# Attention block with key blocks of 128 consecutive keys: g by way of a scratch tensor, squares transposed from contiguous columns

**Trace summary.** The page is one execution under the profiler, slowest core; times in us unless marked ns, Lnnn a source line. Parts: engine busy times, 40 slices in busy tenths (PEclk is TensorE's granted clock), DMA queues, the critical chain, the costliest instruction groups (busy, mean ns, idle before and its releaser), DMA issues.

```text
span 1452.9 us, 26049 instructions
## 1 busy us (share of the span) xinstructions
PE 1385.7 (95%) x8496; PEld 1342.1 (92%) x8496; DVE 1167.9 (80%) x3439; ACT 993.4 (68%) x2888; POOL 712.1 (49%) x1123
## 2 busy tenths in 40 slices
PE   7899999999999999999999999999999999999997
PEld 7799998999899998999989999999999999998996
DVE  5867898778987788777888778887788877888885
ACT  3666767667676777676767667676667766677675
POOL 3455545554545545555465544655446554463333
PEclk9899999999999999999999999999999999999999
DMA  3232223422233222322332223223332333222321
GB/s 96 63 113 77 66 57 85 121 66 68 66 101 95 66 75 70 108 77 68 83 82 86 79 74 88 77 79 85 80 85 66 88 90 81 81 57 78 85 62 59
DMA packets 78119, 115.68 MB, mean 80 GB/s; under 512 B 15264, under 2 KB 53408, under 8 KB 77984
## 3 DMA queue, kind: packets, MB, share of 16 engines
q1 hardware_dynamic: 63968, 94.69, 25.0%
q10 hardware_dynamic: 14016, 19.34, 3.7%
HBM read 38.47 MB, written 18.87 MB: 39 GB/s over the span
## 4 chain that ended last, share of the span: by engine, by line
PE 56%; DVE 40%; issue 1%; SPq 1%; DMA 1%; ACT 0%; POOL 0%; DVEq 0%; ACTq 0%
DVE prob L683 14%; DVE quads L714 13%; PE ps_t L501 8%; PE ps_s L384 8%; PE ps_s L382 7%; PE ps_s L383 7%; DVE pt_lo L705 7%; PE ps_y L382 6%; PE ps_y L384 6%; PE ps_y L383 6%; PE ps_s L390 4%; DVE y_lo L696 3%; DVE phi_hi L673 1%; PE ps_o L433 1%; SPq L254 1%
## 5 line engine op out<-in xcount | busy, mean ns | idle before, releaser
L354 POOL TENSOR_TENSOR pt_lo<-prob,pt_hi 128x128 fp32r<-128x128 f32 x864 | 398.3, 466 | 569.8 <-ACT pt_hi L635 569.6
L683 DVE TENSOR_SCALAR_CACHE_REDUCE prob<-ps_s 128x384 f32<-128x384 f32 x864 | 456.8, 549 | 161.1 <-PE ps_s L384 116.0
L630 ACT ACTIVATE pt_hi<-ps_t 128x256 fp32r<-128x256 f32 x864 | 331.8, 384 | 344.2 <-PE ps_t L501 342.8
L569 ACT ACTIVATE prob<-prob,neg_max 128x768 f32<-128x768 f32 x432 | 404.2, 936 | 52.3 <-DVE neg_max L688 52.3
L705 DVE TENSOR_TENSOR pt_lo<-ps_t,pt_hi 128x256 fp32r<-128x256 f32 x864 | 355.7, 415 | 44.8 <-ACT pt_hi L630 44.4
L501 PE MATMUL ps_t<-ident,prob 128*128 128x128 f32 x1728 | 345.1, 281 | 37.5 <-DVE pt_lo L705 37.5
L501 PEld LDWEIGHTS ps_t<-ident,prob 128*128 128x128 f32 x1728 | 317.3, 199 | 57.3 <-DVE pt_lo L705 56.1
L382 PE MATMUL ps_y<-pt_hi,g_hi 128*128 128x384 f32 x864 | 364.8, 422 | 2.9 <-ACT y_t L575 2.8
L382 PE MATMUL ps_s<-phi_hi,th_hi 128*128 128x384 f32 x864 | 301.7, 349 | 3.8 <-DVE prob L683 3.2
L384 PE MATMUL ps_s<-phi_hi,th_lo 128*128 128x384 f32 x864 | 294.3, 341 | 0.0
L384 PE MATMUL ps_y<-pt_hi,g_lo 128*128 128x384 f32 x864 | 293.5, 340 | 0.0
(11 more groups left out here) (88 smaller groups left out, 1451.0 us busy)
## 6 DMA issues: line engine op xcount, KB each, us to landing
prob<-quads SPq DMA_DIRECT2D x768, 72.0 KB, 2.0
xc<-x SPq DMA_DIRECT2D x48, 384.0 KB, 3.8
res<-x SPq DMA_DIRECT2D x48, 384.0 KB, 3.3
out<-res ACTq DMA_DIRECT2D x47, 384.0 KB, 2.8
out<-res ACTq DMA_DIRECT2D x2, 192.0 KB, 1.9
b_row<-b ACTq DMA_DIRECT2D x1, 192.0 KB, 7.4
w<-w1t ACTq DMA_DIRECT2D x1, 128.0 KB, 4.4
wf<-w2t SPq DMA_DIRECT2D x1, 128.0 KB, 4.2
```

The costliest lines, as they stand in the source:

```text
L354: nc.gpsimd.tensor_tensor(pt0(pt_lo, slot), turned_block(s, key), pt0(pt_hi, slot).bitcast(F32), ALU.subtract).then_inc(lo0_ready, 1)
L569: nc.scalar.activation(prob[:, s % 2, q, cols], prob[:, s % 2, q, cols], ACT.Exp, bias=neg_max[:, s % 2, q:q + 1], accum_out=part_sum[:, s ...
L630: nc.scalar.activation(pt_hi[:, slot, MID:COLS], ps_t[:, t % SLOTS, 0:COLS - MID], ACT.Copy).then_inc(hi_ready, 1)
L683: nc.vector.tensor_scalar(prob[:, s % 2, q, part * UNIT:(part + 1) * UNIT], ps_s[:, u % SLOTS, 0:UNIT], 1.0, None, ALU.mult, ALU.max, accu ...
```

**Old kernel.**

- time, median of 3 runs: 1453.92 us
- time of the profiled execution / its span: 1454.7 us / 1452.9 us
- busy: PE, PEld, DVE, ACT, POOL: 95%, 92%, 80%, 68%, 49% of the span
- chain that ended last: PE, DVE: 56%, 40%
- VectorE transposes of squares (L714): 192, 240.2 us in all
- TensorE transposes (L501): 1728, 345.1 us busy
- moves of squares (L254): 768 DMAs of 72 KB
- wait of ScalarE for the moved squares: 6.6 us in all

**Reference program.**

```python
x_theta = conv1x1(x, w1, b1)                    # 256 -> 128 channels
x_phi = conv1x1(x, w2, b2)
x_g = conv1x1(x, w3, b3)
x_g = x_g.reshape(B, -1, C_MID)                 # (B, 2304, 128)
x_theta = x_theta.reshape(B, -1, C_MID)
x_phi = x_phi.reshape(B, C_MID, -1)
att = softmax(einsum('bnc,bcm->bnm', x_theta, x_phi), axis=-1)
y = einsum('bnm,bmc->bnc', att, x_g).reshape(B, C_MID, H, W)
return x + conv1x1(y, w4, b4)
```

**Patch.** Key block t becomes the keys 128 t to 128 t + 127. TensorE's transposes read 128 contiguous columns. `g` no longer has a key block's rows on the partitions, so each staged chunk of it is written to a scratch tensor in device memory and the whole of it is read back by rows of `x_g`, one DMA an image (2304 pieces of 512 bytes). The 32x32 squares are transposed in three spans of 768 contiguous columns (ticks 7, 9 and 11) instead of four quarters of 576 strided ones, and the squares of each span are moved by 16 DMAs of 24 KB, 48 a step.

```diff
+    SPAN = BLOCKS // PARTS
+    SPAN_COLS = SPAN * QUAD
+    TURN_AT = {7: 0, 9: 1, 11: 2}
+    MOVES = PARTS * QUADS * QUADS
...
-            return prob[:, s % 2, 0, :].rearrange("p (r t a) -> p r t a", r=QUADS, t=BLOCKS)[:, :, t, :]
+            span = prob[:, s % 2, 0, (t // SPAN) * PART:(t // SPAN + 1) * PART]
+            return span.rearrange("p (r t a) -> p r t a", r=QUADS, t=SPAN)[:, :, t % SPAN, :]
...
-                for k in range(QUADS):
-                    sp.wait_ge(quad_turned, QUADS * steps_before + k + 1)
-                    for r, b in [(k, b) for b in range(k + 1)] + [(r, k) for r in range(k)]:
-                        sp.dma_start(prob[b * QUAD:(b + 1) * QUAD, s % 2, 0, r * QUAD_COLS:(r + 1) * QUAD_COLS],
-                                     quads[r * QUAD:(r + 1) * QUAD, b, :, :].rearrange("p t a -> p (t a)")
-                                     ).then_inc(block_moved, 16)
+                for k in range(PARTS):
+                    sp.wait_ge(span_turned, PARTS * steps_before + k + 1)
+                    for r in range(QUADS):
+                        for b in range(QUADS):
+                            lo = k * PART + r * SPAN_COLS
+                            sp.dma_start(prob[b * QUAD:(b + 1) * QUAD, s % 2, 0, lo:lo + SPAN_COLS],
+                                         quads[r * QUAD:(r + 1) * QUAD, k, b, :, :].rearrange("p t a -> p (t a)")
+                                         ).then_inc(block_moved, 16)
+
+            def store_g(n, c, first=False):
+
+                sp.wait_ge(g_staged, STEPS * n + c + 1)
+                if not first:
+                    sp.wait_ge(g_back, 16 * n)
+                sp.dma_start(bass.AP(g_rows.tensor, c * COLS, [[PIX, P], [1, COLS]]),
+                             g_stage[:, c % 2, :]).then_inc(g_out[c % 2], 16)
+
+            def load_g(n, first=False):
+
+                for i in range(2):
+                    sp.wait_ge(g_out[i], 16 * (STEPS // 2) * (n + 1))
+                if not first:
+                    sp.wait_ge(g_ready, GPARTS * n)
+                sp.dma_start(g[:, :].rearrange("p (b m) -> p b m", b=BLOCKS),
+                             bass.AP(g_rows.tensor, 0, [[MID, P], [MID * P, BLOCKS], [1, MID]])).then_inc(g_back, 16)
...
                 if has_next(s, last):
                     move_squares(STEPS * n + s + 1, (s + 1) % STEPS)
+                for c, _t in proj_chunks(s, last):
+                    store_g(n + 1, c)
+                if s == SPLIT_STEP and not last:
+                    load_g(n + 1)
...
-                            pool.wait_ge(g_staged, STEPS * (n + 2))
+                            pool.wait_ge(g_back, 16 * (n + 2))
...
-                                                      prob[:, s % 2, q, t::BLOCKS], ident[:, :])
+                                                      prob[:, s % 2, q, t * MID:(t + 1) * MID], ident[:, :])
...
-                        act.wait_ge(block_moved, 16 * QUADS * QUADS * (g_step + 1))
+                        act.wait_ge(block_moved, 16 * MOVES * (g_step + 1))
...
-            def turn_quarter(steps_before, s, b):
-
-
-                part = ((b + 1) * QUAD_COLS - 1) // PART
-                dve.wait_ge(probs_ready, GROUP * PARTS * steps_before + part + 1)
-                src = prob[:, s % 2, 0, b * QUAD_COLS:(b + 1) * QUAD_COLS].rearrange("p (e t) -> p t e", t=BLOCKS)
-                nc.vector.transpose(quads[:, b, :, :], src).then_inc(quad_turned, 1)
+            def turn_span(steps_before, s, k):
+
+
+                dve.wait_ge(probs_ready, GROUP * PARTS * steps_before + k + 1)
+                nc.vector.transpose(quads[:, k, :, :, :].rearrange("p b t a -> p t b a"),
+                                    prob[:, s % 2, 0, k * PART:(k + 1) * PART].rearrange("p (t b e) -> p t b e", t=SPAN, b=QUADS)
+                                    ).then_inc(span_turned, 1)
```

More of the change, by code:

```diff
@@ L53, in nonlocal_block @@
     GPART = BLOCKS // GPARTS
-    assert GPART * MID == COLS
+    assert GPART * MID == COLS and PART == BLOCKS // PARTS * MID
     assert MID == P and PIX == BLOCKS * MID and BLOCKS == GROUP * STEPS and PIX == UNITS * UNIT
@@ L79, in nonlocal_block @@
     assert G_AT[-1] < 2 * BLOCKS
-    QUAD_COLS = PIX // QUADS
-    QUAD_AT = {7: 0, 8: 1, 10: 2, 11: 3}
+    SPAN = BLOCKS // PARTS
+    SPAN_COLS = SPAN * QUAD
+    TURN_AT = {7: 0, 9: 1, 11: 2}
+    MOVES = PARTS * QUADS * QUADS
     X_AT = (3, 5)
@@ L98, in sem @@
             return ctx.enter_context(nc.semaphore(name))
+        g_rows = nc.dram_tensor("g_rows", [P, PIX], F32, kind="Internal").ap()
         ident = sb("ident", [P, P])
@@ L119, in nonlocal_block @@
         phi_lo = sb("phi_lo", [P, PIX], F32R)
+        g_stage = sb("g_stage", [P, 2, COLS])
         g = sb("g", [P, PIX])
@@ L128, in nonlocal_block @@
         inv_sum = sb("inv_sum", [P, 2, GROUP])
-        quads = sb("quads", [P, QUADS, BLOCKS, QUAD])
+        quads = sb("quads", [P, PARTS, QUADS, SPAN, QUAD])
         pt_hi = sb("pt_hi", [P, RING, COLS], F32R)
@@ L174, in nonlocal_block @@
         g_ready = sem("g_ready")
+        g_out = [sem(f"g_out{i}") for i in range(2)]
+        g_back = sem("g_back")
         scores_copied = sem("scores_copied")
@@ L178, in nonlocal_block @@
         inv_ready = sem("inv_ready")
-        quad_turned = sem("quad_turned")
+        span_turned = sem("span_turned")
         block_moved = sem("block_moved")
@@ L270, in _ @@
                 load_chunk(0, c, 0, free=c >= XS)
+                if c >= XS:
+                    store_g(0, c - XS, first=True)
+            for c in range(STEPS - XS, STEPS):
+                store_g(0, c, first=True)
+            load_g(0, first=True)
             load_res(0, 0, 0)
@@ L341, in _ @@
             pool.wait_ge(ones_ready, 1)
-            pool.wait_ge(g_staged, STEPS)
+            pool.wait_ge(g_back, 16)
             for part in range(GPARTS):
@@ L560, in stage @@
                     act.wait_ge(g_mm, STEPS * n + c + 1)
-                    nc.scalar.activation(g[:, cols], src, ACT.Identity,
+                    if not (prologue and c < 2):
+                        act.wait_ge(g_out[c % 2], 16 * (STEPS // 2 * n + c // 2))
+                    nc.scalar.activation(g_stage[:, c % 2, :], src, ACT.Identity,
                                          bias=b3c[:, 0:1]).then_inc(g_staged, 1)
@@ L750, in _ @@
                 scores(0, 0, u)
-                if 0 <= u - FIRST_TURN < QUADS:
-                    turn_quarter(0, 0, u - FIRST_TURN)
+                if 0 <= u - FIRST_TURN < PARTS:
+                    turn_span(0, 0, u - FIRST_TURN)
             theta_chunk(0, STEPS - 1, prologue=True)
@@ L774, in step @@
                         rest_of_probs(g_step, s, t - 1)
[L775 to L778, removed]
+                    if t in TURN_AT and has_next(s, last):
+                        if t == min(TURN_AT):
+                            dve.wait_ge(block_moved, 16 * MOVES * (g_step + 1))
+                        turn_span(g_step + 1, s + 1, TURN_AT[t])
                     if t == T_LO and not first:
```

**Forecast.** TensorE bounds the undisturbed steps; after the change SyncE's issues close a 42.1 us loop. About 74 us to first tick 1, 1979 us for 47 loops and 25 us make 2078 us; with a little for the clock, 2090 us, range 1870 to 2260.

**Effect.** The edit cost 50.4% of the run time.

The changed kernel takes 2185.97 us (median of 4 runs, 2184.55 to 2189.91) against 1453.93 us beside it: a ratio of 1.504, 95% interval 1.501 to 1.506, so 732 us slower. The span of the profiled execution is 2184.1 us.

A forecast was written before the change was run, and what follows sets the result against it.

The forecast's parts named there:

- Cost by issue, not by byte: SyncE's queue of square moves: each move costs the same whatever its bytes, so 48 a step cost 30.2 us.
- The loop: Tick 1 of one step to the next, through first transpose, 48 issues and landing: 42.1 us, 47 times.
- the sum of 2078 us: Whole kernel: first tick 1 at about 74 us, 47 loops making 1979 us, last step 25 us.
- The 8.2 us: Within a step, from tick 1 to the start of the first transpose for the next step: 8.2 us.
- The clock: TensorE idles some 12 us a loop; its clock may then fall and lengthen the 8.2 us; a little added.
- The projections: Projection work in the steps: falls in the shadow of the issues and adds nothing.
- Scratch tensor of `g`: Stores and load of g sit behind the moves in SyncE's queue and cost at most a few issues.
- The ends of the sum: First tick 1 moves from 54 to about 74 us (32 more issues); the last step keeps its 25 us.
- The way to the other side: Rival on SyncE's queue: issue cost follows bytes, 48 moves take 10 us, about 1430 us; faster given 0.02.

**Why the prediction was right, and which term of it was too small.**

The change makes the kernel slower because it issues 48 DMAs a step for the squares instead of 16, in one in-order queue that spends about 0.63 us on each. 30.5 us of issues no longer fit behind the rest of a 29 us step, and ScalarE waits for them in every step. The number that shows it: the old kernel with nothing changed but its 16 moves cut into 48 took 2191.4 us, and the changed kernel with its moves joined to 16 took 1517.3 us, against 2186.0 and 1453.9 us.

- Cost by issue, not by byte: right. A move held the queue 591 ns at 8 KB and at 24 KB, 590 ns at 72 KB, 599 ns at 72 KB in 96 pieces. 48 issues were priced at 30.2 us and took 30.5 us in the mean from the first to the last.
- The loop (tick 1, first transpose, issues, landing, next tick 1): right in form. It was forecast at 42.1 us and measures 44.40 us in the mean; 47 times the difference is 108 us, which is what the measured time lies above the sum of 2078 us. The 42.1 us hold 1.7 us for the first transpose (8.2 + 1.7 + 30.2 + 2.0); with the 1.25 us that stands in the forecast's working they would be 41.7 us. Measured, in the mean of 47 loops: 11.0 + 1.0 + 30.5 + 1.9 us.
- The term that was mis-sized is the first one, from tick 1 to the start of the first transpose: taken as 8.2 us, it measures 11.0 us, and 2.8 us in each of 47 loops are 133 us. The transpose of contiguous columns took 0.97 us instead of 1.7 us and gave 34 us back; the issues (0.3 us more) and the landing (0.1 us less) make the small rest. The 8.2 us had been read from the very first step, which has no output of a step before it to finish, turn and round: in its stretch to the end of the first transpose TensorE has 58 matmuls, in a middle step of the kernel before 73. That middle step takes 10.5 us to the start of the transpose and 11.7 us to its end, at a granted clock of 1.00. These are its rows (tick 1, transpose) and the stretch from the view by windows (us; busy of PE, PEld, DVE, ACT, POOL, with their instructions; granted clock; DMA share; GB/s):

```profile
762.03 0.51 ACT L635 ACTIVATE pt_hi<-prob 128x128 fp32r<-128x128 f32 x2
...
772.51 1.25 DVE L714 STREAM_TRANSPOSE quads<-prob 128x576 f32<-128x576 f32 x1
...
762.03:773.77 11.74, 11.74 (x73) 11.41 (x72) 10.42 (x39) 8.73 (x27) 7.84 (x13) 1.00 0.14 35
```

- The clock: the forecast allowed for a fall in words and gave it 12 us in all. It does fall. This is how the first step after the change starts, from the same view:

```profile
50.00:72.40 22.40, 1.62 (x11) 1.34 (x9) 2.47 (x11) 0.04 (x2) 6.66 (x7) 0.61 0.15 39
72.39:76.00 3.61, 2.72 (x9) 2.63 (x10) 0.81 (x2) 1.45 (x6) 1.69 (x4) 0.50 0.40 108
76.00:84.07 8.07, 8.07 (x43) 7.87 (x43) 5.38 (x19) 5.48 (x17) 1.84 (x4) 0.82 0.00 0
```

  And the same stretch of the kernel before:

```profile
53.61:63.05 9.44, 9.33 (x58) 9.14 (x57) 7.93 (x27) 7.17 (x23) 3.65 (x9) 1.00 0.13 38
```

  After 22 us with TensorE nearly idle the clock stands at 0.50, its lower level of 1.2 GHz, and the stretch takes 11.7 us (72.39 to 84.07) instead of 9.4 us, though its transpose is 0.28 us shorter. Later steps of the changed kernel start in the same way, here the one whose tick 1 is at 1005.74 (the first two stretches overlap):

```profile
1005.74:1007.90 2.16, 0.66 (x2) 0.69 (x3) 0.42 (x1) 1.83 (x7) 1.53 (x4) 0.50 0.92 249
1007.24:1011.20 3.96, 3.96 (x15) 3.77 (x16) 0.90 (x3) 1.57 (x5) 2.48 (x4) 0.56 0.58 189
1011.20:1028.00 16.80, 16.80 (x110) 16.48 (x109) 14.36 (x44) 13.68 (x41) 7.46 (x13) 1.00 0.08 22
```

  Its stretch to the end of the first transpose is 11.9 us, only 0.2 us longer than in the middle step before, since TensorE worked ahead during the wait and has 55 matmuls left in it instead of 73. What the wait and the low clock cost together shows in the kernel before with its moves cut into 48, which keeps the old layout: the stretch is 12.3 us in the mean against 11.5 us, so 0.8 us a loop, some 35 us in all. Against that kernel the changed one is 0.3 us shorter, which is the shorter transpose. How the 0.8 us divide between the clock and the restart of the stopped engines, the traces do not part.
- The projections add nothing to the loop: borne out. Loops with and without them have means of 44.2 to 44.6 us after the change; before it they ran from 26.7 to 31.5 us.
- Scratch tensor of `g` off the path: borne out. Its stores and its load stand behind the moves in the queue, and only the first split of `g` waited for the load, 8.5 us in the prologue. The kernel before with its moves cut into 48, which has no such tensor, is 5 us slower than the changed one, not faster.
- The ends of the sum: the first tick 1 was forecast at 74 us and came at 72.4 us; the last step was put at 25 us and took 25.0 us.
- The way to the other side, that small moves would be cheap in proportion to their bytes: it fell when the changed kernel moved 8 KB instead of 24 KB by each of its 48 DMAs and took 2183.6 us against 2186.0 us.

The Trainium skill, in "DMA: Bandwidth & Descriptors", section "Bandwidth", says that transfers under 64 KB are dominated by their descriptors and not by their bytes; that is for loads from device memory issued by GpSimd, and here the squares move within the on-chip memory, but the traces agree in direction: from issue to landing 8 KB took 1.8 us, 24 KB 1.9 us and 72 KB 2.0 us. The 0.59 us that a move holds the queue is a time of its own beside these. The Trainium skill, in "Perfetto Trace Analysis", section "DMA Instruction — HWDGE (DVE, Sync)", says that the profiler's bar of a DMA instruction ends when the sequencer is free again and does not hold the data's movement; the traces agree, with bars of 0.59 us and landings of 1.9 us.

**What to carry to other kernels.**

Price a DMA twice: once for the data, and once for its place in the issuing queue. When a change splits transfers, multiply the issue spacing that the trace shows by the new count and hold it against the stretch that hides it; here 16 issues (10 us) hid, and 48 (30.5 us), with the 12 us before them, became the period of the kernel. Where pieces are scattered, one instruction with one more dimension moves them at the cost of a single issue. And take the length of a recurring stretch from a middle step, not from the first one, which lacks the work that a step does for the step before it.

**What the runs showed of the hardware that was not expected.**

- The time of VectorE's 32x32 transposes went with how the source is read: 1250 ns for 576 columns that lie 18 elements apart (2.17 ns a column), 969 ns for 768 contiguous ones (1.26 ns). The Trainium skill has an account of this kind in "SBUF — State Buffer", section "Door 1: The DMA port swizzle (why `[64,N]` ≈ `[32,N]`)": SBUF is read in lines of 16 bytes, and an access that goes to a new line each time pays. Both numbers fit it; no run here isolates it.
- A float32 weight load from columns 18 elements apart has a median of 197 ns, from contiguous ones 140 ns; in the kernel before the contiguous loads of `y_t` have a median of 142 ns beside the 197 ns of the strided ones. TensorE's own pace did not show it: the two transposes of a tick take 0.23 us before and 0.22 us after in the chain.
- The issue time is flat from 8 to 72 KB and from 32 to 96 pieces, but now and then one takes longer, up to 2.0 us; in the changed kernel 37 of 2304 took more than 1 us. The traces do not say why.
